# Weights laid out by the host and read once; the inverse's scale moved to the row transform

### Which function is being tuned?

```python
def _L0_conv_ref(x, w_real, w_imag):
    weight = w_real + 1j * w_imag
    x_ft = jnp.fft.fft2(x, axes=(-2, -1))
    x_sub = x_ft[:, :, :m1, :m2]
    out_sub = jnp.einsum('bimn,iomn->bomn', x_sub, weight[:, :, :m1, :m2])
    out_ft = out_ft.at[:, :, :m1, :m2].add(out_sub)
    return jnp.fft.ifft2(out_ft, axes=(-2, -1)).real
# _L1_conv_ref: a 3x3 convolution, computed through a 512x512 fft and cut
# to 256x256 at an offset, plus bias per channel
x = x + _L0_conv_ref(_gn(x), L0_conv_w_real, L0_conv_w_imag)
x = x + _L1_conv_ref(_gn(x), L1_conv_weight, L1_conv_bias, 1, 1)
```

### What does the change do?

The host writes the mixing weights in the order in which `wmix` holds them (`w_mix`, 128x2x2048), the convolution's taps in the widened form that `wconv` holds (`w_tap`, 128x576), and the bias on all 128 partitions. The mixing weights are loaded once, into the half `t = 0` of `img[1]`, and the half `t = 1` of the second image is fetched without waiting for them. Peaks are taken by one reduction each with absolute values. The split runs on whole 128x2048 tiles, and on ScalarE it stands ahead of the square root of the first image's norm; on VectorE it stands ahead of the normalising of the modes. Eight tables are issued from ScalarE's queue. The factor ALPHA is applied at the eviction of `trow` and no longer at the copies and adds of the bursts.

```diff
-        wflat = gn[:, :, :, :].rearrange("p a b c -> p (a b c)").bitcast(f32)[:, 0:2 * 2048]\
-            .rearrange("p (r f) -> p r f", r=2)
+        wraw = img[1][:, 0].rearrange("p c w -> p (c w)")[:, 0:2 * 2048].rearrange("p (r f) -> p r f", r=2)
+        wide = half[:, :, :].rearrange("p a b -> p (a b)")[:, 0:K3 * TAPW * C]
...
-            for ri, w in enumerate((w_real, w_imag)):
-                sp.dma_start(wflat[:, ri, :], w.rearrange("i (a o) m n -> (i a) (o m n)", a=4))\
-                    .then_inc(weights_in, 16)
...
+            for ri in range(2):
+                sp.dma_start(wraw[:, ri, :], w_mix[:, ri, :]).then_inc(weights_in, 16)
+            sp.dma_start(wide, w_tap).then_inc(taps_in, 16)
+            sp.dma_start(nu[:, BIAS_CD:BIAS_CD + 1], bias_p).then_inc(taps_in, 16)
...
-            for s in range(4):
-                for ri, w in enumerate((w_real, w_imag)):
-                    sp.dma_start(img[1][32 * s:32 * s + 32, ri].rearrange("p c w -> p (c w)"),
-                                 w.rearrange("i o m n -> i (o m n)")).then_inc(slot_in[s], 16)
-
+            for q in QS:
+                fetch(1, 1, 1, q)
             sp.wait_ge(weights_done, 1)
             for q in QS:
-                for t in range(2):
-                    fetch(1, 1, t, q)
+                fetch(1, 1, 0, q)
...
         @block.scalar
         def _(act):
+            for dst, src in ((ident, ident_d), (cf, cf_d), (lt, l_d), (mask2, m2_d), (cst, cst_d), (et, e_d),
+                             (mask_g, mg_d), (sel, sel_d)):
+                act.dma_start(dst[:], src).then_inc(tables_in, 16)
+            act.wait_ge(cleared, 2)
...
                 act.wait_ge(nu_set, 1)
-                for s in range(4):
-                    act.wait_ge(slot_in[s], 32)
-                    rows = slice(32 * s, 32 * s + 32)
-                    for ri in range(2):
-                        src = img[1][rows, ri].rearrange("p c w -> p (c w)").rearrange("p (o g s n) -> p s n g o", o=C, g=4, s=4)[:, s]
-                        dst = wmix[rows, 0, ri].rearrange("p n (g o) -> p n g o", g=4)
-                        nc.scalar.activation(dst, src, ACT.Copy, scale=nu[rows, RNU0:RNU0 + 1]).then_inc(mix_hi, 1)
+                for ri in range(2):
+                    nc.scalar.activation(wmix[:, 0, ri].rearrange("p n o -> p (n o)"), wraw[:, ri], ACT.Copy,
+                                         scale=col(nu, RNU0)).then_inc(mix_hi, 1)
+                nc.scalar.activation(wconv[:, 0, :, 0:TAPW * C], wide.rearrange("p (a f) -> p a f", a=K3), ACT.Copy,
+                                     scale=col(nu, RNU1)).then_inc(mix_hi, 1)
...
+                if not has_prev:
+                    weights_hi()
                 act.wait_ge(var_ready, n + 1)
                 nc.scalar.activation(col(sc, ROOT), col(sc, VE), ACT.Sqrt).then_inc(dev_ready, 1)
-                if not has_prev:
-                    weights_hi()
...
-                    nc.scalar.activation(trow[a], bank[a % 2][:, :], ACT.Copy).then_inc(t_sb, 1)
+                    nc.scalar.activation(trow[a], bank[a % 2][:, :], ACT.Copy, scale=col(nu, ALPHA)).then_inc(t_sb, 1)
...
-                        nc.scalar.activation(half[:, copied % 3, :], bank[SBANK[b][j]][:, :], ACT.Copy,
-                                             scale=col(nu, ALPHA)).then_inc(s_copied, 1)
+                        nc.scalar.activation(half[:, copied % 3, :], bank[SBANK[b][j]][:, :], ACT.Copy)\
+                            .then_inc(s_copied, 1)
...
-                nc.vector.tensor_reduce(col(sc, 4), wflat.rearrange("p r f -> p (r f)"), AX.X, ALU.max).then_inc(dve_setup, 1)
-                nc.vector.tensor_reduce(col(sc, 5), wflat.rearrange("p r f -> p (r f)"), AX.X, ALU.min).then_inc(dve_setup, 1)
...
+                for ri in range(2):
+                    dve.wait_ge(weights_in, 32)
+                    nc.vector.tensor_reduce(col(sc, 4 + ri), wraw[:, ri], AX.X, ALU.max, apply_absolute_value=True)\
+                        .then_inc(dve_setup, 1)
+                dve.wait_ge(taps_in, 32)
+                nc.vector.tensor_reduce(col(sc, 1), wide, AX.X, ALU.max, apply_absolute_value=True).then_inc(peak_col, 1)
...
-                for s in range(4):
-                    rows = slice(32 * s, 32 * s + 32)
-                    for ri in range(2):
-                        dve.wait_ge(mix_hi, 2 * s + ri + 1)
-                        for g in range(4):
-                            src = img[1][rows, ri].rearrange("p c w -> p (c w)")\
-                                .rearrange("p (o g s n) -> p g s n o", o=C, g=4, s=4)[:, g, s]
-                            hi, lo = (wmix[rows, h, ri].rearrange("p n (g o) -> p g n o", g=4)[:, g] for h in range(2))
-                            last = nc.vector.scalar_tensor_tensor(lo, src, nu[rows, RNU0:RNU0 + 1], hi, ALU.mult, ALU.subtract)
+                for ri in range(2):
+                    dve.wait_ge(mix_hi, ri + 1)
+                    last = nc.vector.scalar_tensor_tensor(wmix[:, 1, ri].rearrange("p n o -> p (n o)"), wraw[:, ri], col(nu, RNU0),
+                                                          wmix[:, 0, ri].rearrange("p n o -> p (n o)"), ALU.mult, ALU.subtract)
                 last.then_inc(weights_done, 1)
...
+                if not has_prev:
+                    setup_rest()
                 dve.wait_ge(spec_mm, n + 1)
...
                 for s in range(4):
                     nc.vector.tensor_copy(*xdiag_slot(s)).then_inc(xdiag_ready, 1)
-                if not has_prev:
-                    setup_rest()
...
-                    nc.vector.scalar_tensor_tensor(part, bank[SBANK[b][j]][:, :], col(nu, ALPHA), part, ALU.mult, ALU.add)\
+                    nc.vector.tensor_tensor(part, bank[SBANK[b][j]][:, :], part, ALU.add)\
                         .then_inc(x1_dve, 1)
```

More of the change, by code:

```diff
@@ L26, with bass_spectral_then_conv @@
 DVE_STEPS = 24
-def bass_spectral_then_conv(nc: bass.Bass, x, w_real, w_imag, conv_w, conv_b,
-                            cf_d, l_d, cst_d, e_d, ident_d, rep_d, m2_d, mg_d, dw_d, sel_d, out, samples=B):
+def bass_spectral_then_conv(nc: bass.Bass, x, w_mix, w_tap, conv_b, bias_p,
+                            cf_d, l_d, cst_d, e_d, ident_d, m2_d, mg_d, sel_d, out, samples=B):
     f32, f16 = mybir.dt.float32, mybir.dt.float16
@@ L91, in bass_spectral_then_conv @@
         ones = sb("ones", [P, P], f32)
-        rep = sb("rep", [C, P], f32)
         mask2 = sb("mask2", [P, C, 2], f32)
         mask_g = sb("mask_g", [P, C], f32)
-        dw_is = sb("dw_is", [P, 4], f32)
         sel = sb("sel", [32, 2 * P], f32)
@@ L99, in bass_spectral_then_conv @@
         bank = [ctx.enter_context(nc.psum_tensor(f"bank{k}", [P, 512], f32)) for k in range(8)]
-        wflat = gn[:, :, :, :].rearrange("p a b c -> p (a b c)").bitcast(f32)[:, 0:2 * 2048]\
-            .rearrange("p (r f) -> p r f", r=2)
-        conv_in, taps, wide = (half[:, :, :].rearrange("p a b -> p (a b)")[:, a:b] for a, b in
-                               ((0, 288), (288, 576), (576, 576 + K3 * TAPW * C)))
+        wraw = img[1][:, 0].rearrange("p c w -> p (c w)")[:, 0:2 * 2048].rearrange("p (r f) -> p r f", r=2)
+        wide = half[:, :, :].rearrange("p a b -> p (a b)")[:, 0:K3 * TAPW * C]
         edge_ps = bank[6][:, 0:2 * NBLK].rearrange("p (i j) -> p i j", i=2)
@@ L117, in bass_spectral_then_conv @@
         weights_in = sem("weights_in")
-        slot_in = [sem(f"slot_in{s}") for s in range(4)]
+        taps_in = sem("taps_in")
         bias_in = sem("bias_in")
@@ L125, in bass_spectral_then_conv @@
         nu_set = sem("nu_set")
-        conv_rep = sem("conv_rep")
         mix_hi = sem("mix_hi")
@@ L332, in setup @@
             def setup():
-                pe.wait_ge(tables_in, 160)
+                pe.wait_ge(tables_in, 128)
                 pe.wait_ge(peak_col, 2)
@@ L340, in setup @@
                 nc.tensor.matmul(bank[1][:, 0:2], ones[0:1, :], sc[0:1, 2:4], start=True, stop=True).then_inc(peak_all, 1)
-                nc.tensor.matmul(bank[2][:, 0:288], rep[:, :], conv_in[0:C], start=True, stop=True)
-                nc.tensor.matmul(bank[3][:, 0:1], rep[:, :], nu[0:C, BIAS_CD:BIAS_CD + 1], start=True, stop=True)\
-                    .then_inc(conv_rep, 1)
             def conv_edge(n):
@@ L709, in setup @@
             def setup():
-                dve.wait_ge(weights_in, 64)
-                nc.vector.tensor_reduce(col(sc, 4), wflat.rearrange("p r f -> p (r f)"), AX.X, ALU.max).then_inc(dve_setup, 1)
-                nc.vector.tensor_reduce(col(sc, 5), wflat.rearrange("p r f -> p (r f)"), AX.X, ALU.min).then_inc(dve_setup, 1)
[L714 to L724, removed]
+                for ri in range(2):
[4 more added lines that the diff above has]
+                nc.vector.tensor_reduce(col(sc, 1), wide, AX.X, ALU.max, apply_absolute_value=True).then_inc(peak_col, 1)
+                count[0] += 2
```

(44 more changed lines are left out.)

### What does the profiler show before the change?

One profiled execution on the slowest core, in us unless ns is written; L12 is line 12 of the kernel. 1 busy time (PEld: TensorE's weight loads), 2 busy tenths in 40 slices (PEclk: granted clock), 3 DMA queues, 4 the chain that ended last, 5 costly groups with the idle time before them and its releaser, 6 DMA issues. The chain is left out here.

```text
span 1304.4 us, 29479 instructions
## 1 busy us (share of the span) xinstructions
PE 1041.9 (80%) x12298; PEld 761.3 (58%) x12298; DVE 935.5 (72%) x1992; ACT 560.5 (43%) x922; POOL 519.9 (40%) x503
## 2 busy tenths in 40 slices
PE   3418887969788896969889796988979698887966
PEld 1213764839375583928567492856749284664936
DVE  6887768596776859587785958678595977859541
ACT  1655336253634525263443526344352634435242
POOL 1006336171624517171542708144270815426172
PEclk9657999999999999999999999899999999999978
DMA  9959458494865849496684849468484957847164
GB/s 310 222 127 320 135 161 277 142 332 131 295 226 195 274 126 318 130 316 205 226 276 132 282 144 353 151 223 273 133 285 141 338 170 241 279 142 251 45 218 131
DMA packets 277316, 282.90 MB, mean 217 GB/s; under 512 B 11488, under 2 KB 276672, under 8 KB 276672
## 3 DMA queue, kind: packets, MB, share of 16 engines
q1 hardware_dynamic: 276128, 280.47, 67.1%
q0 software_dynamic: 1056, 0.54, 0.2%
HBM read 145.17 MB, written 134.75 MB: 215 GB/s over the span
## 5 line engine op out<-in xcount | busy, mean ns | idle before, releaser
L371 PE MATMUL bank<-wconv,gn 128*128 128x192 f16 (+2 forms) x5904 | 429.0, 236 | 72.8 <-DVE gn L796 72.8
L371 PEld LDWEIGHTS bank<-wconv,gn 128*128 128x128 f16 x5904 | 416.7, 102 | 79.7 <-DVE gn L796 76.8
L684 POOL TENSOR_TENSOR img<-img,half 128x512 f32<-128x512 f32 x192 | 238.0, 1271 | 310.4 <-ACT half L627 310.4
L827 DVE BATCH_NORM_STATS2 stats<-img 128x6 f32<-128x512 f32 x512 | 307.8, 676 | 0.0
L963 DVE SCALAR_TENSOR_TENSOR img<-bank,nu,img 128x512 f32<-128x512 f32 x320 | 217.3, 743 | 71.0 <-PE bank L507 71.0
L507 PE MATMUL bank<-shared,et 32*128 32x512 f32 x1024 | 170.8, 745 | 66.6 <-DVE img L963 41.2
L783 DVE SCALAR_TENSOR_TENSOR img<-bank,nu,img 128x512 f32<-128x512 f32 x144 | 97.6, 695 | 158.6 <-PE bank L371 156.6
L664 POOL TENSOR_TENSOR gn<-half,gn 128x512 f16<-128x512 f32 x144 | 149.8, 1040 | 79.4 <-ACT gn L559 79.4
L627 ACT ACTIVATE half<-bank,nu 128x512 f32<-128x512 f32 x192 | 124.9, 685 | 117.0 <-PE bank L507 115.9
L657 POOL COPY pk<-img 128x512 f32<-128x512 f32 (+1 forms) x112 | 109.0, 973 | 116.8 <-PE bank L387 116.8
L507 PEld LDWEIGHTS bank<-shared,et 32*128 32x128 f32 x1024 | 54.2, 217 | 163.6 <-DVE img L963 97.4
(11 more groups left out here) (122 smaller groups left out, 973.3 us busy)
## 6 DMA issues: line engine op xcount, KB each, us to landing
img<-in_x_dram SPq DMA_DIRECT2D x128, 1024.0 KB, 8.4
out_dram<-img SPq DMA_DIRECT2D x124, 1024.0 KB, 10.3
img<-in_L_conv_w_real_dram SPq DMA_DIRECT2D x4, 1024.0 KB, 26.8
img<-in_L_conv_w_imag_dram SPq DMA_DIRECT2D x4, 1024.0 KB, 31.4
out_dram<-img SPq DMA_DIRECT2D x4, 520.0 KB, 5.8
out_dram<-img SPq DMA_DIRECT2D x4, 504.0 KB, 7.0
gn<-in_L_conv_w_real_dram SPq DMA_DIRECT2D x1, 1024.0 KB, 4.8
gn<-in_L_conv_w_imag_dram SPq DMA_DIRECT2D x1, 1024.0 KB, 7.5
```

Of the source, the lines that this page charges most:

```text
L371: last = nc.tensor.matmul(conv_ps(u)[:, at:at + (hi - lo) * C], gn[:, gh, j, 2 - a:2 - a + P], wconv[:, wh, a, lo * C:hi * C], start=(j == ...
L684: nc.gpsimd.tensor_tensor(part, part, half[:, copied % 3, :], ALU.add).then_inc(x1_pool, 1)
L827: last = nc.vector.bn_stats(stats[:, c, :], img[k][:, :, c, :])
```

### How long did it take before?

| | |
|---|---|
| time, median of 3 runs | 1306.07 us (1305.2 to 1306.11) |
| the profiled execution | 1306.28 us, its span 1304.4 us |
| TensorE matmul busy | 1041.9 us (80%) |
| TensorE weight load busy | 761.3 us (58%) |
| VectorE busy | 935.5 us (72%) |
| ScalarE busy | 560.5 us (43%) |
| GpSimd busy | 519.9 us (40%) |
| HBM traffic over the span | 215 GB/s |

### What happened to the run time?

Run time went down by 2.5%.

| | before | after |
|---|---|---|
| time, median of 4 runs | 1306.09 us (1305.2 to 1306.95) | 1273.37 us (1271.46 to 1274.74) |
| the profiled execution's span | 1304.4 us | 1271.4 us |
| VectorE busy | 935.5 us | 887.7 us |
| ScalarE busy | 560.5 us | 528.3 us |
| TensorE matmul busy | 1041.9 us | 1042.6 us |

The ratio is 0.9748, 95% interval 0.9732 to 0.9765: the kernel is 32.7 us faster.

A forecast was written before the change was run, and what follows sets the result against it. The prediction took the first image's late mixing, behind the weight split, as the bound: 1306.1 - 31.4 (earlier mixing) - 1.3 (taps, warmer TensorE) - 1 (scale) = 1272.4 us; predicted 1272 us, between 1264 and 1279 us.

The forecast's parts named there:

- the setup: First image, before mixing: mixing starts near 59 us instead of 90.2 us, 31.4 us earlier.
- the 2.3 us of gain forecast behind it: After mixing starts: taps' widening 0.3 us, warmer TensorE 1 us, adds without scalar operand 1 us over 16 images.
- What held the split up: First image: VectorE's weight split waits for ScalarE's strided copies and the second weight load; TensorE stands still 38.4 us.
- Statistics near 42 us: First image: statistics begin near 19.5 us, end near 42 us after the last quarter lands, about 2 us earlier.
- ScalarE's copies 4.6 us: First image's split: three wide ScalarE copies take about 4.6 us, by 0.6 us for 512 columns; root follows near 49 us.
- VectorE's split 5.5 us: First image: VectorE finishes the norm and splits two tiles and the taps in about 5.5 us.
- modes 2.7 us: First image, before mixing: VectorE normalises the modes in 2.7 us.
- The second image in by about 70 us: Second image's load ends by about 70 us, long before it is needed, so the gain is kept.
- Widening of the taps 0.3 us: The taps' widening, which went on beside TensorE, is removed and gives perhaps 0.3 us.
- a warmer TensorE 1 us: A warmer TensorE gives perhaps 1 us, beside the earlier start of mixing.
- Scale at the rows, 1 us over 16 images: Bursts: 20 adds per image lose a scalar operand, row evictions grow 0.09 us each; GpSimd's adds end the stage; 1 us.
- The way to slower: Bursts: 320 plain adds contend with GpSimd like line 796; at 0.3 us more each, 96 us return, 1368 us; slower 0.02.

### Why the prediction held, and which of its steps missed

The forecast was 1272 us (1264 to 1279), the measured time 1273.37 us. That it is so close is partly luck, for two misses cancel: the setup gave 2.3 us more than forecast, and of the 2.3 us of gain forecast behind it the profiled executions show none (33.0 us of the span against 33.7 us of the setup). Both misses are small: executions of one kernel differ by 3 us.

**The main cause.** The gain is the earlier mixing of the first image: 90.23 us before, 56.55 us after, 33.7 us, and the spans differ by 33.0 us. Before, two things held it up side by side: the second load of the weights, of which a quarter landed every 10 us, and VectorE's split in 32 strided instructions, 8.2 us for a quarter. Taking away the load alone (read once, but split as of old) gave 1301.6 us, mixing at 85.0 us. Taking away the strided split alone (the load kept) gave 1300.98 us, mixing at 85.1 us. The kernel before ran at 1307.46 us beside them, and a kernel with both taken away, in the same order of work, at 1274.02 us. So one alone is worth some 6 us and both together 33 us.

**What held the split up.** The step said that it waits for ScalarE's strided copies and the second load, and that both go. The second load was right. Of the strided work it named the wrong engine: with the load gone and the strides kept, ScalarE's copies ended at 73.25 us and VectorE's instructions at 84.9 us, and mixing waited for VectorE. The change takes the strides away on both engines, so the time did not suffer from it.

**Statistics near 42 us.** Forecast: they begin near 19.5 us (24.6 less 4.4 is 20.2) and end near 42 us, held by a last quarter of the image that lands at 37 to 38 us. They began at 19.0 us, but the quarter was in at 35.1 us and they ended at 39.9 us. This is the term that was mis-sized, and it makes about 2 of the 2.3 us. The last quarter came at 35 to 36 us in all five kernels that had half of the second image queued behind it, and at 38.6 us in the one that had the second load of the weights there instead: that load also delayed the end of the first image. The path was another than the sum's, too. The variance was ready at 42.5 us, but its root came only at 46.7 us, since ScalarE was at the copies of the split from 40.9 us on, right behind its last eviction of the first image's transform. So the last quarter held up the mixing through TensorE and ScalarE, and VectorE's statistics had about 4 us to spare.

**ScalarE's copies 4.6 us, VectorE's split 5.5 us, modes 2.7 us.** They took 4.6 us (40.87 to 45.4), 5.5 us (48.38 to 53.9) and 2.6 us. So all three held. The first does not come out of the figure that it was said to rest on: 4672 columns at 0.6 us for 512 are 5.5 us, and only with a fixed part taken off each instruction is it 4.6 us. With the split put back to its old place, behind the root and the modes, mixing started at 56.1 us and the time was 1274.02 us: the new place brought nothing by itself. In the profiled executions the old place even took about 1 us less from the last quarter's landing to the mixing (20.3 and not 21.4 us).

**The second image in by about 70 us.** Its transfers ended near 67 us, and it was first used at 88.9 us, so the gain was kept as forecast.

**Widening of the taps 0.3 us, a warmer TensorE 1 us.** From the first mixing to the first transfer of the halo it was 34.9 us before (90.23 to 125.10) and 34.7 us after (56.55 to 91.2). So 0.2 us came, and no warmer TensorE: in the 26 us of the bursts the mean granted clock was 0.72 of full speed before (98 to 124 us) and 0.71 after (64 to 90 us), a mean of its two levels of 1.2 and 2.4 GHz. TensorE had again waited ahead of the mixing, 8.9 us and not 38.4 us, and its granted clock was down to 0.57 in that stretch (33 to 56 us).

**Scale at the rows, 1 us over 16 images.** The step said that VectorE gains tens of ns on each add, but that GpSimd's adds end the stage. The add went from 743 to 683 ns, VectorE was busy 16 us less with them, and from the first to the last mixing it took 1128.4 us instead of 1128.2 us. With the factor put back the kernel took 1274.51 us and not 1273.37 us, ratio to the kernel before 0.9749 against 0.9748, each known to within 0.0017. So the term is between nothing and the 1 us that was forecast, and these runs can't tell which. That it is small was right, and the reason was only half seen. GpSimd's adds run without a gap from the third burst on, and its copies and low halves for the convolution follow them; and VectorE's low half of the halo (a subtraction), which the convolution waits for, ended 0.08 to 0.10 us behind the last of such a gapless string of GpSimd's instructions in every image. What VectorE or ScalarE saves in the bursts moves that end little or not at all: this is argued from the trace, and the run with the factor put back agrees. With the halo's values moved to PSUM, and nothing else, this instruction fell from a median of 3.69 us to 0.23 us and the kernel to 1195.97 us.

**The way to slower: the plain add meets GpSimd as the halo's subtraction does (228 to 5195 ns before).** It did not happen: all 320 adds took 671 to 693 ns while GpSimd worked. The reason given, that these adds read one operand from PSUM, was borne out by moving one operand of the halo's subtraction to PSUM: the same operation, beside the same work of GpSimd, went from 298 to 5823 ns down to 226 to 229 ns. The Trainium skill says this in "SBUF — State Buffer", section "Who interferes with whom": a VectorE instruction with two SBUF inputs contends with a GpSimd instruction that reads SBUF, and one with at most one SBUF input, outside the modes that use both ports, does not. The trace agrees in both halves, with 298 to 5823 ns and 226 to 229 ns.

### What carries over to other kernels?

Where two limits run side by side, each hides the other: price them apart, and take both away or expect little, as here 6 us for either and 33 us for both. One-time work ahead of a pipelined loop costs its full length, so a layout that lets it run on 128 partitions in contiguous tiles is worth more than any saving in the loop that is off the path. And look for a short instruction whose duration swings: its median of 3.7 us, where 0.23 us is its own, was worth 77 us together with the higher clock that came with it, more than twice this whole change.

### What did the runs show of the hardware?

- A 128x66 subtraction on VectorE with both inputs in SBUF was held behind a whole string of GpSimd's instructions, up to 5.8 us, over several that followed each other without a gap, and not only behind the one that was running. In all 16 images it ended 0.08 to 0.10 us behind one of them, and in none did it get in between two that followed each other without a gap.
- The number of partitions made no difference to these instructions, the step of the reads did. ScalarE's copy of 2048 columns took 1984 ns on 128 partitions and 1990 ns on 32, and 3705 ns on 32 with the weights read with a step of 64 elements. VectorE took 2349 ns for 2048 columns on 128 partitions, 2340 ns on 32, and 4 x 1082 ns on 32 in four parts with the step (there the written tile was also addressed in runs of 32 elements).
- The second load went to 32 partitions at a time and moved slowly at full DMA share. The windows of the kernel before show it (busy us of each engine with its instructions in brackets, granted clock, DMA share, GB/s), mostly the first image's load in the first line and the second load alone in the others:

```profile
27.00:37.00 10.00, 5.87 (x48) 2.09 (x44) 10.00 (x18) 4.98 (x6) 0.00 (x0) 1.00 1.16 333
47.00:57.00 10.00, 4.87 (x23) 4.73 (x23) 5.81 (x19) 7.42 (x2) 0.00 (x0) 0.50 1.01 210
57.00:67.00 10.00, 0.00 (x0) 0.00 (x0) 9.99 (x11) 7.56 (x2) 0.00 (x0) 0.50 0.99 203
```

333 GB/s for transfers to 128 partitions, with the beginning of the second load in it (348 GB/s from 20 to 30 us), and 203 to 210 GB/s for those to 32, which makes 10 us for a quarter of 2.1 MB. No run changed only the partitions of this load, so the cause is not shown here. The Trainium skill has a reason in "SBUF — State Buffer", section "Door 1: The DMA port swizzle": 32 partitions reach 8 of the 16 ports, 189 GB/s at 1 MiB against 328 GB/s for 128 partitions. The trace's two rates lie near these.
- A scalar operand read per partition cost ScalarE 90 to 92 ns for an instruction (595 and 685, 596 and 688 ns) and VectorE 60 ns (683 and 743 ns, there with the multiplication that it serves).
